# Per-engine instruction orders, expert pairs joined between chunks, and work moved from VectorE to ScalarE and GpSimd in a two-layer transformer kernel

### What does this kernel compute?

```
x = x + attention(norm(x))   # 16 heads of 8, relative-position tables rel_k, rel_v clipped at +-20, softmax
x = x + feed(norm(x))        # RMS norm; per token a 16 x 16 softmax over its heads (keys, values by a
                             #   64-wide bottleneck); + input; RMS norm; gate = softmax(8); sum of 8 experts (128 x 128)
x = x + taylor(norm(x))      # 8 heads of 16, linear attention on features (1, x, x*x/sqrt(2)), divided by max(den, 1e-5)
x = x + moe(norm(x))         # top 2 of 8: softmax scores ranked with gate_b; expert(h) = silu(h w1 * h w3) w2, width 176;
                             #   + one shared expert
```

### What does the change do?

*Orders.* Instead of one list there is one for each of PE, ACT, DVE and POOL: `ENGINE_AT` gives every piece a place on every engine, and `MOVED` shifts the places of t = 0, 6 and 7.

*Banks.* In the late stage of t = 6 and 7, chunks alternate between banks 3 and 0, the turned weights have bank 2, joins alternate between banks 1 and 2. For t = 7 the expert pairs alternate between banks 6 and 4, and the Taylor products rotate over 6, 4 and 5, so that none is in bank 7, the one weighed into. `late_before` finds the last user of a bank and `late_free` waits for it.

*Expert pairs.* The chunks are issued in the order 0, 1, 8 / 2, 3, 9 / ... (`IN_TURN`: two experts' first units and the chunk `NX + k` = 9 + k with their rest), the shared expert's last. A join of two experts needs three chunks, no longer all thirteen. The joins of pairs come first, the shared expert with the biases last; joins of pairs no longer wait for the turned weights.

*Work moved.* From DVE to ACT: the scalings of `scale0`, `scale1` (its `xl`) and `scale2`, two instructions each, and the two copies of v to `v17`. ACT's form is x * root + (-mean * root); POOL makes the last factor with two more tiny products ahead of and behind its root. From DVE to POOL: the softmax subtraction (512 wide), the scaling by the sums and the product in `divide3` (256 wide), and two products of the ranking (128 wide).

The core of the diff, in the order of the file: the orders, the banks, then ACT's part, POOL's (its `root1` and `soft`) and PE's (`taylor` of t = 7, `join`):

```diff
+IN_TURN = [x for k in range(NP) for x in (2 * k, 2 * k + 1, NX + k)] + [NE]
...
+ENGINE_AT = {"PE": [-400, -302, -271, -218, -116, 40, 133, 0, 60, 120, 180, 240, 300, 360, 420, 89, 109, 137, 153, 185, 211, 241,
...
+def in_turn(at):
+    placed = [(t * PERIOD + at[k] + (MOVED[t][k] if t in MOVED else 0), k, t) for k in range(len(ALL)) for t in range(B)]
+    return [(t, ALL[k]) for _, k, t in sorted(placed)]
+TURNS = {engine: in_turn(at) for engine, at in ENGINE_AT.items()}
...
+        def late_bank(t, name, n):
+            if t < B - 2:
+                return bank[3]
+            return {"route": bank[3], "chunk": bank[3 * (n % 2)], "turn_rw": bank[2], "join": bank[1 + n % 2]}[name]
+        def expert_bank(t, n):
+            return b_rv if t == B - 1 and n % 2 else b_a
+        def taylor_bank(t, h):
+            if t < B - 1:
+                return (b_b, b_a)[h % 2]
+            return (b_a, b_rv, b_o)[h % 3]
...
+            def normed(dst, src, rs, nb):
+                for c in range(C):
+                    a = act.activation(dst[:, c], src[:, c], idn, scale=rs[:, c:c + 1], bias=nb[:, c:c + 1])
+                return a
...
+                if name == "scale0":
+                    act.wait_ge(*raised(rstd_a, t, 3))
+                    act.wait_ge(*raised(xnT_ps, t, 0))
+                    normed(xn, xin, rs_a, nb_a).then_inc(xn_ready[0], 1)
...
+                elif name == "scale2":
+                    act.wait_ge(*raised(rstd_y, t, 1))
+                    act.wait_ge(*raised(hT_ps, t, 1))
+                    for c in range(C):
+                        a = act.activation(h2[:, c], y[:, c], copy, scale=rs_b[:, 0, c:c + 1])
+                    a.then_inc(h2_ready[0], 1)
...
                 elif name == "sum3":
+                    act.wait_ge(*raised(v3_ps, t, 1))
+                    for c in range(C):
+                        a = act.activation(view(v17, c * V17, [[D1 + 1, H1], [1, D1]]), view(b_b, c * E, [[D1, H1], [1, D1]]), copy)
+                    a.then_inc(v3_ready[0], 1)
...
+                    g.tensor_tensor(nb_b[:], mv_b[:, :, 0], minus[:], ALU.mult).then_inc(rstd_b[0], 1)
                     g.tensor_tensor(rs_b[:], ve_b[:], view(expo, 0, [[0, 2], [1, C]]), ALU.pow).then_inc(rstd_b[0], 1)
+                    pool.wait_ge(*raised(rstd_b, t, 2))
+                    g.tensor_tensor(nb_b[:], nb_b[:], rs_b[:, 0], ALU.mult).then_inc(rstd_b[0], 1)
...
+                elif name == "soft":
+                    pool.wait_ge(*raised(l_max, t, 1))
+                    g.tensor_tensor(view(lg, 0, [[H0, C * H0], [1, H0]]), view(lg, 0, [[H0, C * H0], [1, H0]]),
+                                    view(lmx, 0, [[1, C * H0], [0, H0]]), ALU.subtract).then_inc(l_sub[0], 1)
...
+                    else:
+                        pe.wait_ge(*raised(sq_ready, t, 2 * n - 1))
...
+                            a = mm(taylor_bank(t, 2 * n + half)[:, kc * S:(kc + 1) * S], chunk(k3[rows:rows + P // 2], kc), q3h[rows:rows + P // 2, n],
...
+                    dst = late_bank(t, "join", n)
+                    late_free(t, "join", n)
+                    if n == NP:
+                        pe.wait_ge(*raised(rwT_ready, t, 1))
                         pe.wait_ge(*raised(hid_ready, t, HPAIRS))
+                    else:
+                        pe.wait_ge(*raised(hid_ready, t, (3 * n + 2) // 2 + 1))
...
-            turns(piece)
+            turns("PE", piece)
```

More of the change, by code:

```diff
@@ L323, in build, with late_before, turns @@
         block = ctx.enter_context(nc.Block())
[L325 to L335, removed]
+        def late_bank(t, name, n):
+            if t < B - 2:
+                return bank[3]
+            return {"route": bank[3], "chunk": bank[3 * (n % 2)], "turn_rw": bank[2], "join": bank[1 + n % 2]}[name]
+        def late_before(t, name, n):
+            used = [p for p in LATE if p[0] in ("route", "turn_rw", "join") or p[0] == "chunk" and p[1] < NCH]
+            same = [p for p in used[:used.index((name, n))] if late_bank(t, *p) is late_bank(t, name, n)]
+            return same[-1] if same else None
+        def expert_bank(t, n):
[4 more added lines that the diff above has]
+            return (b_a, b_rv, b_o)[h % 3]
+        def turns(engine, piece):
+            for t, (name, n) in TURNS[engine]:
                 piece(t, name, n)
@@ L524, in rest @@
                     for half in range(2):
-                        act.activation(sq[:, 2 * half + n % 2], (b_b, b_a)[half][:], ACT.Square, scale=0.5 ** 0.5,
+                        act.activation(sq[:, 2 * half + n % 2], taylor_bank(t, 2 * n + half)[:], ACT.Square, scale=0.5 ** 0.5,
                                        bias=half_root[:]).then_inc(sq_ready[0], 1)
@@ L634, in rest @@
                     g.tensor_tensor(rs_c[:], ve_c[:, 0], expo[:, 0:C], ALU.pow).then_inc(rstd_d[0], 1)
+                elif name == "rank":
+                    pool.wait_ge(*raised(sc_steps, t, 5))
+                    g.tensor_tensor(tied[:], tied[:], view(w, W_AT["earlier"][0], [[0, C], [NE, NE], [1, NE]]), ALU.mult).then_inc(sc_steps[0], 1)
+                    pool.wait_ge(*raised(sc_steps, t, 6))
+                    g.tensor_tensor(above[:], above[:], tied[:], ALU.add).then_inc(sc_steps[0], 1)
                 elif name == "store":
@@ L639, in _ @@
             pool.wait_ge(ones_set[0], 1)
-            turns(piece)
+            turns("POOL", piece)
         @block.vector
@@ L1224, in rest @@
                             rows = half * P // 2
-                            a = mm((b_b, b_a)[half][:, kc * S:(kc + 1) * S], chunk(k3[rows:rows + P // 2], kc), q3h[rows:rows + P // 2, n],
+                            a = mm(taylor_bank(t, 2 * n + half)[:, kc * S:(kc + 1) * S], chunk(k3[rows:rows + P // 2], kc), q3h[rows:rows + P // 2, n],
                                    start=True, stop=True, tile_position=(rows, 0))
@@ L1300, in rest, with late_free @@
                             for j in range(2):
-                                a = mm(o[:, j * E:(j + 1) * E], chunk(hu[:, e + j], c), wc("W2main", (e + j) * E, (e + j + 1) * E),
+                                a = mm(o[:, j * E:(j + 1) * E], chunk(hu[:, 3 * n + j], c), wc("W2main", (e + j) * E, (e + j + 1) * E),
                                        start=False, stop=True, skip_group_check=True)
                     a.then_inc(eo_ps[0], 1)
+            def late_free(t, name, n):
+                before = late_before(t, name, n)
+                if before is None:
+                    return
+                was, k = before
+                if was == "route":
+                    pe.wait_ge(*raised(r_steps, t, 2))
+                elif was == "chunk":
+                    pe.wait_ge(*raised(u_ready, t, k + 1))
+                elif was == "turn_rw":
+                    pe.wait_ge(*raised(rwT_ready, t, 1))
+                else:
+                    pe.wait_ge(*raised(eo_acc, t, 2 * C * (k + 1)))
```

163 lines of the change are left out of this document (78 added, 85 removed), and 40 rows, old and new, of tables (ENGINE_AT, MOVED).

### Where does the old version spend its time?

One profiled execution on the slowest core, in us unless ns is written; L12 is line 12 of the kernel. 1 busy time (PEld: TensorE's weight loads), 2 busy tenths in 40 slices (PEclk: granted clock), 3 DMA queues, 4 the chain that ended last, 5 costly groups with the idle time before them and its releaser, 6 DMA issues. The chain is left out here.

```text
span 770.7 us, 16746 instructions
## 1 busy us (share of the span) xinstructions
PE 659.4 (86%) x6432; PEld 520.3 (68%) x6432; DVE 554.9 (72%) x1337; ACT 387.9 (50%) x907; POOL 146.0 (19%) x178
## 2 busy tenths in 40 slices
PE   2688566987999999999999999999998997787886
PEld 1567445765787788778777787678776874565655
DVE  2322578569768986899679977898679867876263
ACT  3365235446556754674556555656565544225240
POOL 2413201330233023300520051104220101011000
PEclk9999787999899999999999999999999999799798
DMA  5502000200110002000200011001100010000000
GB/s 126 217 1 22 15 1 1 26 12 2 14 16 9 1 15 22 9 1 2 27 17 1 2 23 21 1 2 21 16 1 2 8 16 1 0 8 1 0 8 7
DMA packets 75908, 13.43 MB, mean 17 GB/s; under 512 B 69803, under 2 KB 74933, under 8 KB 75701
## 3 DMA queue, kind: packets, MB, share of 16 engines
q1 hardware_dynamic: 73202, 10.78, 7.8%
q0 software_dynamic: 384, 1.05, 0.5%
q10 hardware_dynamic: 2244, 0.55, 0.3%
HBM read 8.95 MB, written 3.16 MB: 16 GB/s over the span
## 5 line engine op out<-in xcount | busy, mean ns | idle before, releaser
L475 ACT ACTIVATE pm<-bank,nmx 128x256 f32<-128x256 f32 x256 | 100.6, 476 | 129.5 <-DVE nmx L760 129.5
L760 DVE TENSOR_REDUCE nmx<-bank 128x2 f32<-128x512 f32 x128 | 82.2, 684 | 48.9 <-PE bank L1083 48.8
L1094 PE MATMUL bank<-w,pm 128*128 128x128 f32 x512 | 83.3, 288 | 22.4 <-ACT pT L483 15.5
L483 ACT ACTIVATE pT<-bank 128x512 f32<-128x512 f32 x128 | 77.0, 602 | 43.7 <-PE bank L1094 42.5
L1073 PE MATMUL bank<-kT,qbd 64*64 64x256 f32 x1024 | 90.1, 415 | 9.4 <-POOL qr L585 9.3
L1112 PE MATMUL bank<-tv,pT 128*128 128x128 f32 (+1 forms) x512 | 81.0, 281 | 7.5 <-ACT pT L483 7.5
L1094 PEld LDWEIGHTS bank<-w,pm 128*128 128x128 f32 x512 | 60.9, 147 | 37.8 <-ACT pm L475 20.8
L970 DVE SCALAR_TENSOR_TENSOR hu<-bank,w,ha 128x256 f32<-128x256 f32 x104 | 49.9, 481 | 48.8 <-ACT ha L540 48.5
L1112 PEld LDWEIGHTS bank<-tv,pT 128*128 128x128 f32 x512 | 68.9, 193 | 16.8 <-issue 8.2
L540 ACT ACTIVATE ha<-bank,w 128x256 f32<-128x256 f32 x104 | 49.8, 479 | 48.9 <-PE bank L1272 48.9
L1271 PE MATMUL bank<-xfT,w 128*128 128x256 f32 x208 | 66.4, 401 | 7.5 <-DVE hu L970 7.4
(11 more groups left out here) (202 smaller groups left out, 1305.8 us busy)
## 6 DMA issues: line engine op xcount, KB each, us to landing
w<-wpack_dram SPq DMA_DIRECT2D x1, 3944.0 KB, 12.2
xin<-x_in_dram SPq DMA_DIRECT2D x8, 128.0 KB, 2.1
d_qdh<-qdh SPq DMA_DIRECT2D x8, 128.0 KB, 2.1
d_rv<-rvs SPq DMA_DIRECT2D x64, 16.0 KB, 2.2
out_dram<-xo POOLq DMA_DIRECT2D x8, 128.0 KB, 2.6
qc<-d_qdh SPq DMA_DIRECT2D x15, 64.0 KB, 3.8
tv<-d_ev SPq DMA_DIRECT2D x1, 736.0 KB, 4.5
w<-wpack_dram SPq DMA_DIRECT2D x1, 513.0 KB, 4.5
```

The source lines that it names most:

```text
L475: a = act.activation(pm[:, s % 2, c, j], b_s[c][:, j * S:(j + 1) * S], exp, bias=nmx[:, i:i + 1])
L483: act.activation(view(pT, (c * RTC + 2 * s) * C * P, [[1, 2 * C * P]]), b_t[:], copy).then_inc(pT_ready[0], 1)
L760: v.tensor_reduce(nmx[:, i:i + 2], b_s[c][:].rearrange("p (j k) -> p j k", j=2), AX_X, ALU.max, negate=True).then_inc(max_ready[0], 1)
L1094: a = nc.tensor.transpose(b_t[:, (j * 2 + kc) * P:(j * 2 + kc + 1) * P], chunk(pm[:, s % 2, c, j], kc), ident)
```

### What were the times without the change?

| | |
|---|---|
| median of 3 runs | 770.97 us (770.21 to 772.57) |
| the profiled execution | 772.51 us; span from first to last instruction 770.7 us |
| mean granted TensorE clock | 0.955 of full speed |
| PE busy | 659.4 us (86% of the span) |
| PEld busy | 520.3 us (68%) |
| DVE busy | 554.9 us (72%) |
| ACT busy | 387.9 us (50%) |
| POOL busy | 146.0 us (19%) |

### What was expected?

TensorE, nearly full, was taken to bound the steady part and a chain of waits the last part; 772.5 - 13 (tail) - 10 (steady) - 5 (start) = 744.5 us, 743 in the median's terms, range 724 to 762.

### What happened to the run time?

New time over old: 0.9694, so faster.

The changed kernel takes 747.25 us (median of four; its profiled execution 747.96, span 746.2) against 771.77 for the kernel before in all its runs, 24.5 us less. One of the four executions took 850.28 us at a mean granted clock of 0.743, where the others had 0.968 to 0.977, and the ratio goes by the others alone (their median is 746.54): 0.9694, 95% interval 0.9658 to 0.973. The forecast was 743, range 724 to 762.

What follows compares the result with a forecast made beforehand.

Steps and rivals of the forecast that it cites:

- The steady term (10 us): Steady stretch: separate orders per engine remove PE's loose waits, 10 us; ends 0 (new gaps replace the old) and 17.3.
- the three waits that can be pulled apart: PE's waits from 200 to 600 us for pT (4.8), hu (3.1) and the turned weights (2.9): 10.8 us.
- The start (5): First sequence: new orders issue the next scores behind fewer transposes, four gaps at 1.2 us; 5 us, ends 0 and 10.
- Moved work (0 in sum): Work moved off DVE, 5.1 us a sequence: costs and savings on the chain of t = 7 cancel.
- The experts (1.2): Expert products of t = 7 alternate two banks instead of sharing one; gain bounded by 1.2 us, taken as 1.2.
- Taylor (7): Taylor products of t = 7 rotate over three banks: 18.0 us become 11.0, saving 7; bounds 0 and 9.
- Late joins (6.2): Late stage of t = 7: joins 0 and 1 stand around the last chunk, saving 6.2 us; ends 3 and 8.
- the two sums: Chain of t = 7: 1.9 us longer through moved work, against 1.8 us saved on DVE; taken to cancel.
- The tail as a whole: End of the kernel: 1.2 + 7 + 6.2 = 14.4 us, less 1.4 for chunks and joins of t = 6: 13.
- POOL gives the relief back: Rival: each microsecond POOL gains stops DVE as long, so steady and start gains vanish; 758 us, chance 0.22.
- ACT becomes the hostage: Rival: ACT's queue waits for POOL with exponentials and pT evictions behind, costing 32 us; 775 us, chance 0.06.
- every loose wait goes: Rival: steady 17.3, start 10, tail 22 us gained, the clock's dips gone too; 722 us, chance 0.10.

Runs made afterwards that it cites:

- v_split: Changed kernel, but TensorE issues its product of v for t = 0 to 6 two pieces later; 743.69 us, ratio 0.9667.
- dve_back: Changed kernel with all moved work given back to VectorE, new orders, banks and joins kept; 768.4 us, ratio 0.9975.
- one_order: Changed kernel, but all engines walk one list sorted by the old places, without shifts for t = 0, 6 and 7; 791.31 us, ratio 1.0276.
- banks7_back: Changed kernel with the expert pairs and Taylor products of t = 7 in the old banks; 754.76 us, ratio 0.98.
- old_order_old_work: Changed kernel with the old single list and old division of work; only banks and the order of chunks and joins stay changed; 760.24 us, ratio 0.9879.
- pool_back: Changed kernel with GpSimd's softmax subtraction, two 256-wide products and two ranking steps given back to VectorE; 757.91 us, ratio 0.9857.
- v_back: Changed kernel with only the two copies of v back on VectorE, in the piece where they stood before; 771.04 us, ratio 1.0034.

### Why was the prediction right in sum and wrong in a part?

*The steady term (10 us) failed.* The step was "I count the three waits that can be pulled apart", 10.8 us, of which 10 were taken. They did shrink, by 6.0, and 5.3 came back on onT, sq and v, which the range's lower end had named ("new gaps replace the old") and the value taken had not. The measured 0.5 us also holds 2.5 us that t = 7's attention gave back (79.1 us from x1 to x1, 76.6 before; PE is busy 1.7 us longer in it). PE's full queue as the bound was right: v_split took one wait out and got all of it. The sign named for this term, a period near 79 us, did not come (80.4).

*The start (5) was right in kind and too small:* 8.7. It is the orders' work, since dve_back has it in full (226.2) and one_order has none (237.7). How much of the 8.7 is order and how much is clock is open within the spread of 4: from 135 to 165 and from 165 to 200 us the clock was 0.94 and 0.90 before and 1.00 in the changed kernel.

*Moved work (0 in sum) was wrong.* It was priced as busy time and hops on the chain of t = 7. In the new orders it takes steps out of DVE's queue that stand ahead of what PE waits for: without it they lose 17.7 us of span, 13.7 of them in the middle. How much of this a better place on DVE would win back is open; for the copies of v one place won two thirds. In the tail the scalings alone were worth 5.0, where the two sums were to cancel.

*The experts (1.2) were mis-sized:* the additions went from 8.6 to 5.6, 3.0 us. DVE's 7.82 busy of 9.0 were taken as a bound, but the 24 instructions of that stretch include the chunks of t = 6, which can go elsewhere.

*Taylor (7) came near by luck.* In its own terms, from the first product to the end of the second weighing, 18.0 became 11.8: 6.2. All of it was put down to the three banks. banks7_back takes the rotation away, and only 1.8 us are lost (13.5). The other 4.5 came without it: an estimated 3.9 is the clock, which was 0.50 for 8 us before, and 0.6 is the join ahead of the second weighing, now a pair (2.0 us, 702.79 to 704.81) instead of the shared expert (2.6 at the same clock). The sum for the kernel after was made of durations at a clock of 1.00, 1.07 for a weighing that had just taken 1.94, and so took back without a word what the clock had cost. What made the clock fall is open: in banks7_back PE stands longer for the squares (1.51 us, twice), and the clock stays at 1.00. old_order_old_work has 11.8 as well, so the new orders are not needed for it.

*Late joins (6.2):* 5.3, from PE's routing to DVE's last addition. An estimated 1.5 of it is the clock again: before, the second half of the first join took 2.05 us and the next half of a join 1.63 (starts at 756.43, 758.48 and 760.11), where at 1.00 their like took 1.28 and 0.87 (755.15 to 756.43, 760.11 to 760.98).

*The tail as a whole* has 15.3 us: 3.0, 6.2 and 5.3 for the three terms, and 0.8 for the rest, where the prediction took 1.4 off. In this rest, 3.3 us are gained from x1 of t = 7 to its second root, which stood in the sum with nothing, 3.4 are lost between that root and the Taylor products, and 0.9 are gained behind these two stretches. About 5.4 of the 15.3 are the estimated clock.

*The rivals.* That POOL gives the relief back falls: DVE is busy 22.9 us less, and pool_back is slower. The Trainium skill's shared interface (GPSIMD Engine Reference, section 1, Specifications) does show in the earlier trace rows. It still shows in the changed kernel, where DVE's other 16-element product (`gl`, line 977) takes 571 ns on average (619 before), but POOL's added instructions met no long product. Whether they would stretch one is not shown.

That ACT becomes the hostage was priced at 32 us, by waits at the head of ACT's queue with exponentials behind them. In the changed kernel such a wait exists, for POOL's second root, 0.76 us a sequence:

```profile
ACT hh L589 <- POOL rs_b L726: 3.8, 5, 0.9
```

PE, however, waits only 0.4 us for exponentials from 200 to 600. In the old order the new work costs 29.7, close to the price, but by another way: ACT does not stand there for POOL's roots, it is busy with the scalings, and what PE misses are the copies of v and k. The separate lists kept this away, as the text against that rival had it; on DVE v_back shows the like with 18.1 us. That every loose wait goes falls with the steady part, though of its dips of the clock the one in the Taylor part did go (from 626.4 to 674 the clock is still 0.86).

### What carries over to other kernels?

Where engines run lists in order, price a moved instruction by what stands behind it in the new queue and who waits for that, not by its length: two copies of 0.49 us together were worth 18 us in one place and 6 one piece later. A new order and a new division of work are best judged as one change: here each alone lost and both together gained. Waits counted in a full queue are no forecast of what reordering gives, since others can take their place; one way that worked was to put ready work into such a wait, as v_split did. When a stretch is priced from rows, look at the clock that they ran at: a sum of durations at the higher clock takes back what the lower one had cost, whatever the change does.

### What had not been expected of the hardware

The Taylor part of t = 7 ran at a granted clock of 1.00 instead of 0.77 (PE busy 9.96 of 12 us; 15.54 of 18.1 before), and from 690 to 740 us the clock is 1.00 throughout. That its products stand closer is not the reason, since banks7_back has 1.00 with the old banks and 13.5 us. DVE's 16-element product in the ranking fell from 578 to 175 ns on average although POOL works 21 us more from 200 to 600: it depends on which instructions of the two meet, not on POOL's share, and the product `gl` still takes up to 1.09 us. ACT's scaling with a bias takes 497 ns, against 394 for the one without (line 589).
